# A graph network kernel: the second attention pass's narrow one-hot, the first layer norm and the output bias change engines

**Profile.** The page is one execution under the profiler, slowest core; times in us unless marked ns, Lnnn a source line. Parts: engine busy times, 40 slices in busy tenths (PEclk is TensorE's granted clock), DMA queues, the critical chain, the costliest instruction groups (busy, mean ns, idle before and its releaser), DMA issues. The chain is left out here.

```text
span 6181.9 us, 123850 instructions
## 1 busy us (share of the span) xinstructions
PE 4639.3 (75%) x28727; PEld 3213.6 (52%) x28728; DVE 4393.2 (71%) x12094; ACT 3105.7 (50%) x6122; POOL 3120.4 (50%) x3091
## 2 busy tenths in 40 slices
PE   5757754888888756766676686666666799999999
PEld 2322323666676645555555565555555644444455
DVE  9989987788888657888888757888888732231131
ACT  1852851777777624888888534555555500000000
POOL 2762761777777506777777417777777410000000
PEclk9989986999999979999999888999999899999999
DMA  2000000333333313555555204555555145555579
GB/s 67 0 3 1 0 24 27 116 117 117 118 118 118 96 34 120 165 167 166 165 165 165 84 29 138 154 154 154 154 153 155 62 161 187 175 185 189 179 258 321
DMA packets 475996, 767.10 MB, mean 124 GB/s; under 512 B 128094, under 2 KB 370206, under 8 KB 475836
## 3 DMA queue, kind: packets, MB, share of 16 engines
q1 hardware_dynamic: 352236, 491.05, 23.9%
q0 software_dynamic: 121344, 273.06, 16.1%
q10 hardware_dynamic: 2256, 0.89, 0.1%
HBM read 542.57 MB, written 220.82 MB: 123 GB/s over the span
## 5 line engine op out<-in xcount | busy, mean ns | idle before, releaser
L814 POOL DMA_INDIRECT ACC<-tab_kv,STAGE x1664 | 1632.4, 981 | 511.6 <-issue 461.0
L1502 ACT ACTIVATE PS<-PS,X 128x512 f32<-128x512 f32 x1456 | 964.6, 663 | 152.4 <-PE PS L1108 75.2
L1108 PE MATMUL PS<-ITEM 128*128 128x512 f16 x1456 | 569.5, 391 | 550.1 <-ACT PS L1502 546.1
L814 POOL DMA_INDIRECT SCR<-tab_h,STAGE x832 | 794.1, 954 | 316.1 <-issue 192.7
L2109 DVE TENSOR_TENSOR ACC<-ACC,PS 128x137 f32 (+1 forms) x2288 | 748.8, 327 | 219.4 <-PE PS L1098 89.4
L1076 PE MATMUL PS<-Q,SCR 128*128 x4992 | 694.8, 283 | 80.6 <-issue 74.8
L1076 PEld LDWEIGHTS PS<-Q,SCR 128*128 128x128 f32 x4992 | 638.7, 194 | 197.0 <-issue 179.5
L1094 PE MATMUL PS<-SCR 128*128 128x137 f32 x3328 | 557.8, 316 | 237.5 <-DVE ACC L2109 237.5
L773 POOL DMA_INDIRECT placed<-ACC,X x464 | 497.9, 1073 | 395.0 <-DVE X L1833 243.5
L1094 PEld LDWEIGHTS PS<-SCR 128*128 128x128 f32 x3328 | 484.8, 212 | 335.9 <-DVE ACC L2109 293.3
L965 PE MATMUL PS<-Q 128*128 128x416 f16 x2304 | 457.8, 342 | 160.0 <-DVE Q L1869 159.1
(11 more groups left out here) (409 smaller groups left out, 8754.0 us busy)
## 6 DMA issues: line engine op xcount, KB each, us to landing
ACC<-adj SPq DMA_DIRECT2D x206, 896.0 KB, 4.7
adj<-X SPq DMA_DIRECT2D x936, 128.0 KB
adj<-ITEM SPq DMA_DIRECT2D x520, 128.0 KB
LISTS<-adj SPq DMA_DIRECT2D x67, 896.0 KB, 4.6
ACC<-tab_kv,STAGE POOLq DMA_INDIRECT x1664
SCR<-tab_h,STAGE POOLq DMA_INDIRECT x832
tab_kv<-SCR SPq DMA_DIRECT2D x14, 896.0 KB, 4.0
placed<-ACC,X POOLq DMA_INDIRECT x464, 2.2
```

The lines of the kernel that those rows point to most:

```text
L814: nc.gpsimd.indirect_dma_start(G[:, q, j, 0:w], None, table, bass.IndirectOffsetOnAxis(STAGE[:, u, q * S4 + j:q * S4 + j + 1], 0))\
L1108: nc.tensor.matmul(CLASS_SUM[k % 2], OHS1[:, k % ring, :], OHD[:, k % ring, :], start=False, stop=True, skip_group_check=True).then_inc(ad ...
L1502: nc.scalar.activation(CLASS_SUM[(k + 1) % 2], CLASS_SUM[k % 2], ACT.Copy, scale=KEEP[:, bass.ds(i, 1)])\
```

**Timings so far.**

| what | us |
|---|---|
| time, median of 3 runs (6186.94 to 6191.65) | 6188.33 |
| the profiled execution's own time | 6183.7 |
| span of the profiled execution | 6181.9 |
| busy PE / VectorE (DVE) / ScalarE (ACT) / GpSimd (POOL) | 4639.3 / 4393.2 / 3105.7 / 3120.4 |
| POOL L814, the gathers of att0 and att1, 1664 of them: busy; idle before them | 1632.4; 511.6 |
| DVE L2117 and L2118 are the narrow and the wide one-hot of an item: L2118, 1456 of them | 539.2 |

**Task.**

```python
def _layernorm(x, g, b):
    mu = jnp.mean(x, axis=-1, keepdims=True)
    var = jnp.mean(jnp.square(x - mu), axis=-1, keepdims=True)
    return (x - mu) * jax.lax.rsqrt(var + 1e-05) * g + b
...
for l in range(L):
    xn = _layernorm(x, ln1_g[l], ln1_b[l])
    ...
    pos = xn @ Wpos[l] + bpos[l] + deg[:, None] * Wdeg[l][0] + bdeg[l]
    xp = xn + pos
    q = (xp @ Wq[l] + bq[l]).reshape(n, H, HD)
    k = (xp @ Wk[l] + bk[l]).reshape(n, H, HD)
    v = (xp @ Wv[l] + bv[l]).reshape(n, H, HD)
    att = jnp.einsum('ehd,ehd->eh', q[dst], k[src]) / scale
    ...
    msg = (v[src] * alpha[:, :, None]).reshape(-1, D)
    aggr = jax.ops.segment_sum(msg, dst, num_segments=n)
    x = x + (aggr @ Wo[l] + bo[l])
    h = jax.nn.gelu(_layernorm(x, ln2_g[l], ln2_b[l]) @ W1[l] + b1[l], approximate=False)
    x = x + (h @ W2[l] + b2[l])
```

**Patch.** Three things are changed. (1) In att1 too, ScalarE makes the narrow one-hot of each group's second item, by two activations (|x - lo|, then relu(1 - that)), and VectorE leaves it out. (2) In d0 and d1 the first norm (x - mean) / deviation moves from VectorE to ScalarE, as scale times x plus shift; VectorE makes the shift, minus mean times scale, in one small operation more for each of the two parts of the statistics. (3) The output bias bo is no longer added to all of Y by GpSimd at the end of an attention pass; in e0 and e1 VectorE adds it to the projection of each group as it takes that out of PSUM into the tile OWN, and adds OWN to Y in a second operation. TensorE may reuse the PSUM bank after the first of the two (`oc`).

```diff
@@ -56,7 +56,7 @@
 CLASSES = NT * NW
 PLAN = {"diff": (0, (3, 2, 3, 2), 5), "att0": (10 * STEPS // PB, (3, 2, 3, 2), 5), "att1": (20 * STEPS // PB, (2, 2, 2, 2), 4)}
 SLOTS = 28 * STEPS // PB
-LIFT_PASS, LIFT_PLACE = "att0", 1
+LIFT_PASSES, LIFT_PLACE = ["att0", "att1"], 1
 SPARE = NW * P * NT
 CHUNK = 2048 // P
 EXTRA_FROM = 26
@@ -203,8 +203,8 @@
         T7S = [tmp(7), tmp(1)]
         KVS = [tmp(i, 2).rearrange("p (t d) -> p t d", t=TG) for i in (5, 3)]
         STS, MVS = (ITEM[:, at:at + NT * w].rearrange("p (t w) -> p t w", w=w) for at, w in ((0, 6), (NT * 6, 2)))
-        SDS, RSTDS = ITEM[:, NT * 8:NT * 9], ITEM[:, NT * 9:NT * 10]
-        assert NT * 10 <= 2 * W4
+        SDS, RSTDS, SHIFTS = (ITEM[:, NT * i:NT * (i + 1)] for i in (8, 9, 10))
+        assert NT * 11 <= 2 * W4
 
         def fourth(i):
             return SCR[:, i * W4:(i + 1) * W4]
@@ -212,6 +212,7 @@
         NODES = [SCR[:, (6 + i) * W4:(7 + i) * W4] for i in range(2)]
         tile_homes = [ACC[:, i * QJ * W4 // 2:(i + 1) * QJ * W4 // 2] for i in range(3)] + [LISTS[:, NT * D // 2:NT * D // 2 + QJ * W4 // 2]]
         TAKEN = [XB, XG]
+        OWN = ITEM[:, 2 * W4:2 * W4 + TG * D].rearrange("p (t d) -> p t d", t=TG)
         TILES4 = [home.bitcast(F16).rearrange("p (j w) -> p j w", j=QJ) for home in tile_homes]
         EXT = ACC[:, 3 * QJ * W4 // 2:3 * QJ * W4 // 2 + NW * W4]
         IDENT16 = ITEM[:, 0:P // 2].bitcast(BF16)
@@ -820,9 +821,6 @@
                 with pool.Fori(1, GTURNS) as it:
                     for u in range(4):
                         block_of(it, u, False)
-                if kind == "att":
-                    pool.wait_ge(w_e, 16 * E_LOADS * PASSES.index(name))
-                    nc.gpsimd.tensor_tensor(Y[:, :, :], Y[:, :, :], over_tiles(row["bo"], NT), ALU.add)
                 end_phase(pool, "pool")
 
             def split_rows():
@@ -1116,7 +1114,7 @@
                     item(*own[0])
                     if exists(gi + 1):
                         expand(it if u < 3 else it + 1, (u + 1) % 4)
-                    item(*own[LIFT_PLACE], lifted=gi if name == LIFT_PASS else None)
+                    item(*own[LIFT_PLACE], lifted=LIFT_PASSES.index(name) * GROUPS + gi if name in LIFT_PASSES else None)
                     summed(it, u)
                     for each in own[2:]:
                         item(*each)
@@ -1247,7 +1245,7 @@
                     if g + 1 < NG:
                         normed(g + 1)
                     wait(pe, s, "gelu", (g + 1) * (FF // P))
-                    wait(pe, s, "ot", min(g + 3, NG))
+                    wait(pe, s, "oc", min(g + 3, NG))
                     wait(pe, s, "ft", g)
                     products(Rt[1], [((lambda j, c=c: HT[:, c, j * P:(j + 1) * P]), WF2[:, c, :])
                                      for c in range(FF // P)], s["o2"])
@@ -1256,7 +1254,7 @@
                 project(0)
                 wait(pe, s, "atc", 1)
                 aggregate(1)
-                wait(pe, s, "ot", 1)
+                wait(pe, s, "oc", 1)
                 project(1)
                 normed(0)
                 for g in range(NG):
@@ -1508,7 +1506,7 @@
 
                 def lift_narrow(it, u):
 
-                    n = it * 4 + u
+                    n = LIFT_PASSES.index(name) * GROUPS + it * 4 + u
                     i, k, ring = items_of(name, it, u)[LIFT_PLACE]
                     nc.scalar.activation(NEAR, IOTA[:, :], ACT.Abs, scale=-1.0, bias=LOK[:, bass.ds(i, 1)])\
                         .then_inc(ad["near"], 1)
@@ -1533,7 +1531,7 @@
                         copy(it if u < 2 else it + 1, (u + 2) % 4)
                     for each in items_of(name, it, u)[0:2]:
                         item(it, *each)
-                    if name == LIFT_PASS and exists(gi + 1):
+                    if name in LIFT_PASSES and exists(gi + 1):
                         lift_narrow(it if u < 3 else it + 1, (u + 1) % 4)
 
                 act.wait_ge(ad["opened"], passes + 1)
@@ -1543,7 +1541,7 @@
                     ins = nc.scalar.activation(CLASS_SUM[0].rearrange("p (k w) -> p k w", w=D),
                                                ZERO[:, :].unsqueeze(1).broadcast_to([P, W4 // D, D]), ACT.Copy)
                 ins.then_inc(ad["kept"], 1)
-                if name == LIFT_PASS:
+                if name in LIFT_PASSES:
                     lift_narrow(0, 0)
                 copy(0, 0)
                 copy(0, 1)
@@ -1603,6 +1601,16 @@
                     nc.scalar.activation(SDS[:, first:last], MVS[:, first:last, 1], ACT.Sqrt, bias=EPS[:, 0:1])\
                         .then_inc(s["sd"], 1)
 
+                def normed(g):
+
+                    wait(act, s, "inv", min(g, 1) + 1)
+                    wait(act, s, "xt", g)
+                    for j in range(TG):
+                        t = g * TG + j
+                        ins = nc.scalar.activation(XN[:, j, :], Y[:, t, :], ACT.Identity,
+                                                   scale=RSTDS[:, t:t + 1], bias=SHIFTS[:, t:t + 1])
+                    ins.then_inc(s["xn"], 1)
+
                 def placed(g):
 
                     wait(act, s, "pos", g + 1)
@@ -1615,10 +1623,13 @@
                     nc.scalar.activation(EX[:, :, :], ATT[:, :, :], ACT.Exp).then_inc(s["ex"], 1)
 
                 deviations(0, 0, TG)
+                normed(0)
                 copied(T1, R[0], s, "xt", "xtc", 0, **norm1)
+                placed(0)
                 deviations(1, TG, NT)
-                placed(0)
+                normed(1)
                 copied(T1, R[0], s, "xt", "xtc", 1, **norm1)
+                normed(2)
                 for g in range(NG):
                     if g + 1 < NG:
                         placed(g + 1)
@@ -1626,6 +1637,8 @@
                         self_exp(g - 1)
                     if g + 2 < NG:
                         copied(T1, R[0], s, "xt", "xtc", g + 2, **norm1)
+                    if g + 3 < NG:
+                        normed(g + 3)
                 self_exp(NG - 1)
                 end_phase(act, "act")
                 edge_pass(f"att{l}")
@@ -2165,10 +2178,10 @@
                                         over_heads(M[:, u % 2, :, D:D + HEADS]), ALU.mult).then_inc(s["msg"], 1)
                         sums(2, 3)
                         for n, each in enumerate(ahead[1:]):
-                            item(*each, lifted=name == LIFT_PASS and n == 0)
+                            item(*each, lifted=name in LIFT_PASSES and n == 0)
 
                 for n, each in enumerate(items_of(name, 0, 0)):
-                    item(*each, lifted=name == LIFT_PASS and n == LIFT_PLACE)
+                    item(*each, lifted=name in LIFT_PASSES and n == LIFT_PLACE)
                 if kind == "att":
                     V.memset(M[:, :, :, D + HEADS:L1W], 1.0)
                 if kind == "diff":
@@ -2244,15 +2257,8 @@
 
                     wait(dve, s, "sd", part + 1)
                     once.link(V.reciprocal(RSTDS[:, first:last], SDS[:, first:last]))
-
-                def normed(g):
-
-                    wait(dve, s, "xt", g)
-                    for j in range(TG):
-                        t = g * TG + j
-                        ins = V.tensor_scalar(XN[:, j, :], Y[:, t, :], MVS[:, t, 0:1], RSTDS[:, t:t + 1],
-                                              ALU.subtract, ALU.mult)
-                    ins.then_inc(s["xn"], 1)
+                    V.scalar_tensor_tensor(SHIFTS[:, first:last], MVS[:, first:last, 0], -1.0, RSTDS[:, first:last],
+                                           ALU.mult, ALU.mult).then_inc(s["inv"], 1)
 
                 def projected(g):
 
@@ -2277,15 +2283,10 @@
 
                 moments(0, 0, TG)
                 inverted(0, 0, TG)
-                normed(0)
                 moments(1, TG, NT)
                 inverted(1, TG, NT)
-                normed(1)
-                normed(2)
                 for g in range(NG):
                     projected(g)
-                    if g + 3 < NG:
-                        normed(g + 3)
                     scored(g)
                 end_phase(dve, "dve")
                 edge_pass(f"att{l}", 1)
@@ -2312,7 +2313,9 @@
 
                     own = Y[:, g * TG:(g + 1) * TG, :]
                     wait(dve, s, "o", g + 1)
-                    V.tensor_tensor(own, own, Rt[1], ALU.add).then_inc(s["ot"], 1)
+                    V.tensor_tensor(OWN, Rt[1], over_tiles(row["bo"]), ALU.add).then_inc(s["oc"], 1)
+                    wait(dve, s, "oc", g + 1)
+                    V.tensor_tensor(own, own, OWN, ALU.add).then_inc(s["ot"], 1)
                     wait(dve, s, "ot", g + 1)
 
                 def moments(src, g, slot):
```

More of the change, by code:

```diff
@@ L406, in build @@
             "a": "mv sd h t tc mm hp st free", "b": "mv sd cp s t ty tc mm zt ztc z",
[2 rows of a table removed]
[2 rows of a table added]
         }
```

(6 more changed lines are left out.)

**After the run.** The edit hardly moved the run time (-0.36%).

The kernel takes 6164.45 us (median of 6 runs, 6159.18 to 6165.86), against 6188.49 us before (median of 6 runs, 6177.34 to 6191.65): ratio 0.9964, 95% interval 0.9952 to 0.9976 (the two medians alone give 0.9961). The profiled execution's span went from 6181.9 to 6163.5 us, 18.4 us less.

| stretch | before, us | after, us | difference |
|---|---|---|---|
| up to d0 (not changed) | 2288.75 | 2284.06 | -4.7 |
| d0 | 108.33 | 108.89 | +0.6 |
| att0, gathers | 1074.36 | 1076.88 | +2.5 |
| att0, tail | 28.63 | 14.32 | -14.3 |
| e0 | 129.70 | 131.41 | +1.7 |

A forecast was written before the change was run, and what follows sets the result against it. The prediction took GpSimd's gathers to pace att1 and its bias add to hold up the pass end: 6188 - 27 (pass ends) - 3 (one-hots) - 3 (norm) + 5 (residual adds) = 6160 us, range 6146 to 6173.

The forecast's parts named there:

- 27 us forecast at the two pass ends: Ends of att0 and att1: without GpSimd's bias add about 13.5 us come back at each, 27 us together.
- 5 us forecast as lost in stages e0 and e1: Each residual add becomes two; only the first two groups' adds count, 2.3 us each pass, 5 us lost.
- the step that was only half right: End of att1: VectorE's half-precision one-hot lasts 14.00 us beside GpSimd's 13.39 us add, everything behind it waiting.
- the end of att0, which it had not read: Tail of att0: assumed, unread, to give back as much as the end of att1, about 13.5 us.
- The narrow one-hot in att1 buys nothing: att1 runs at GpSimd's gather pace, so taking half the narrow one-hots off VectorE gains almost nothing; 3 us allowed.
- That ScalarE would not become the limit in att1: ScalarE idles 1.9 us a group before its exp, room for two operations; otherwise 62 us slower, slower given 0.04.
- The norm on ScalarE, 3 us forecast: d0 and d1: first normalisation (1.62 us) leaves VectorE, second costs about the same on ScalarE; about 1.5 us each gained.

**Why the prediction was right, and where its reasons were not.**

The prediction was 6160 us, in a range of 6146 to 6173, 28 us gained; measured were 6164.45 us and 24 us. The two large terms held: 27 us forecast at the two pass ends, 28.5 measured; 5 us forecast as lost in stages e0 and e1, 5.5 measured. The two small ones, 3 us each for the narrow one-hot in att1 and for the norm, showed no gain.

**The main cause.** The gain is the removal of GpSimd's bias add from the end of the two attention passes. With that part alone the kernel took 6159.23 us against 6178.5 us for the kernel before on the same chip, ratio 0.9966 (interval 0.9954 to 0.9979); the whole change measured 0.9964. The stretch from the last gather to the next stage fell from 28.63 to 14.32 us in att0 and from 24.61 to 10.45 us in att1, 28.5 us together; the forecast was 27.

**Why the add cost so much: the step that was only half right.** The prediction saw that VectorE's half-precision one-hot lasted 14.00 us beside the 13.39 us add, and took that wait as the cause. Two limits lay almost on top of each other there. GpSimd itself also came late: 13.4 us of add, then 8.6 to 8.7 us until the next stage could begin, measured where GpSimd was last. Before the change that makes, as an estimate, 4816.29 + 8.6 = 4824.9 us in att1, while VectorE ended at 4826.4 us, and 3485.8 + 8.6 = 3494.4 against 3496.8 us in att0. When the add was cut into seven with a wait between them, VectorE was held for 2.4 us at a time and ended at 4814.8 us, and the stage still began at 4827.1 us. So the wait of VectorE alone was not worth 13.5 us at each pass end, but, by this estimate, some 1.5 us in att1 and 2.4 in att0; taking the add off GpSimd removes both limits at once. The add's 13.4 us stood in both, so the amount came out right; as the prediction had not looked at GpSimd's own way out of the pass, that was partly luck. That the end of att0, which it had not read, gave as much as that of att1 was an assumption that held.

**The narrow one-hot in att1 buys nothing: right in its outcome, incomplete in its reason.** The prediction held that GpSimd's gathers set the pace and hardly waited for VectorE, so that work taken off VectorE buys almost nothing, and allowed 3 us. With that move alone the kernel took 6181.23 us, ratio 1.0003 (0.9993 to 1.0013). But VectorE's limit lay just as close: with a quarter of the gathers of att1 left out, the kernel took 6179.09 us against 6179.95, because VectorE's side of a group, its work and what it waits for inside the group, takes 5.07 us. That GpSimd's gaps were 0.30 us whichever cause stood behind them showed that GpSimd was busy, not that VectorE had room. The chain that ended last had said so before the change: from 3760 to 4640 us it ran over VectorE's work, and only with the one-hot moved did it go over wholly to the gathers (57.6%, the rest their gaps). Both were at their limit, GpSimd at 5.1 us and VectorE at 5.07 us a group, so easing either alone is worth next to nothing. With the quarter of the gathers gone, the same move took off 38.4 us (one run of each). In the change as it stands the 0.25 us saved a group became waiting for gathered rows, 100.5 us over 171 groups instead of 3.0 over 172. First to last gather of att1 took 1067.9 and 1070.4 us in the two kernels with four gathers and the move, and 1062.5 to 1066.6 us in the four without; whether the move costs a few us is left open.

**That ScalarE would not become the limit in att1: right.** Its two operations take 0.40 us each and its idle time before the exp went from 1.9 to 1.2 us a group.

**The norm on ScalarE, 3 us forecast: not borne out.** The forecast had the first group's normalisation leave VectorE ahead of the statistics, and the second cost about the same on ScalarE. d1 took 108.08 us, within the 108.0 to 110.9 us of the seven kernels that kept the old norm; d0 took 108.89 us, 0.5 us more than any of them (108.26 to 108.41). No run moved the norm alone. In d1 the statistics of the other 42 tiles did start 1.6 us earlier, counted from the stage's first work, but the next normalisation took ScalarE 2.80 us, where VectorE had taken 1.89 and the prediction had put the same; and ScalarE's square root for it now stood behind a copy that ended at 3632.3 us. The lead was used up: that normalisation ended 20.5 us after the stage's first work, against 20.4 before.

**The price in e0 and e1, 5 us forecast: 1.7 and 3.8 us measured, 5.5 in sum.** The six kernels with the old residual add took 129.1 to 130.0 us in e0 and 141.9 to 142.3 us in e1, the two with the new one 131.4 in e0 and 146.1 and 146.4 in e1. In e1 a part has another cause than the extra operation: the second norm shifted into GpSimd's join of X and Y and took 3.76 us instead of 1.89.

The forms of VectorE's work that were held here are named by the Trainium skill, page "SBUF — State Buffer", section "Who interferes with whom": VectorE and GpSimd share a pair of ports, taken by certain VectorE modes of tensor_scalar, and by a tensor_tensor with two inputs in SBUF against a GpSimd operation that reads SBUF, and the later one blocks fully. The traces agree: a half-precision tensor_scalar took 14.00 us instead of 0.28, a tensor_tensor with two SBUF inputs 2.36 us instead of 0.68, while adds with one input in PSUM kept their 0.3 us. That page of the Trainium skill has the lock held for one instruction. Here seven adds that followed without a gap kept a one-hot out through all of them, 15.05 us.

**What to carry to other kernels.**

When an engine is held at the end of a stage, look also at when the engine that holds it would itself let the stage end: if both come to nearly the same time, freeing one gives next to nothing, and only moving the work away does. An engine whose instructions follow at their plain issue pace is at its limit, but that doesn't show that the engine it works with has room; look at which of the two the chain that ended last runs over in that stretch, and take work off each in turn to see. Where work moves to another engine, price it by that engine's own rows, and look at what it will now stand behind in that engine's order.

**What the runs showed of the hardware that was not expected.**

- Seven GpSimd adds of about 2 us without a gap (14.22 us) held a half-precision one-hot of VectorE, which took 15.05 us; gaps of 0.07 us between them, made by a semaphore wait, cut the hold to 2.42 us.
- After the gathers of a pass and the adds, 8.57 to 8.70 us went by from GpSimd's last add to the next stage (seen at three pass ends where VectorE was done earlier: both with the seven pieces and waits, and att1 with the one-hot alone moved). What GpSimd does in that time no record shows. Out of stage d1, where it had only computed, its first gather started 2.6 us after its last operation, an index load included; out of e1, where it had only computed too and was the last, its next operation started 0.17 to 0.18 us after, in all eight traces.
